# Moving PSUM copies, a bias copy and low parts within the engines' queues of a graph network kernel

**Profile.** How to read it: one execution, slowest core, us unless ns; L and a number is a source line. 1 busy time by engine, 2 the same in 40 slices (tenths; PEclk the granted TensorE clock), 3 DMA queues, 4 the chain that set the end, 5 groups by cost and what they waited for, 6 DMA issues and landing times.

```text
span 307.3 us, 4664 instructions
## 1 busy us (share of the span) xinstructions
PE 295.5 (96%) x1410; PEld 237.7 (77%) x1410; DVE 232.1 (76%) x644; ACT 175.6 (57%) x375; POOL 24.0 (8%) x49
## 2 busy tenths in 40 slices
PE   8969899999999999999999999999999999999991
PEld 5757678788887778888888878888888777888871
DVE  2796877968969996448968998438968999335794
ACT  2975754678875443268865633259884743215444
POOL 3100000000000240000000060000000051000112
PEclk9999999999999999999999999999999999999998
DMA  7503234501104326302203134502200033400002
GB/s 257 196 0 106 103 136 140 203 18 63 59 34 106 127 79 198 143 0 68 68 34 102 68 115 161 202 0 68 68 34 34 21 115 139 136 0 0 6 31 102
DMA packets 12256, 27.23 MB, mean 89 GB/s; under 512 B 1362, under 2 KB 2132, under 8 KB 12116
## 3 DMA queue, kind: packets, MB, share of 16 engines
q1 hardware_dynamic: 11956, 26.03, 25.0%
q10 hardware_dynamic: 288, 1.05, 1.0%
HBM read 22.88 MB, written 4.19 MB: 88 GB/s over the span
## 4 chain that ended last, share of the span: by engine, by line
PE 82%; DVE 10%; issue 2%; ACT 2%; DMA 1%; POOL 1%; POOLq 0%; DVEq 0%; ACTq 0%
PE bank L328 80%; PE bank L550 2%; DMA x<-xt_dram 1%; PE bank L381 1%; DVE H L1159 1%; DVE cw_lo L1033 1%; DVE first L1185 1%; ACT H L649 1%; POOL rstd L922 1%; DVE V_lo L1094 1%; DVE xr L1390 0%; DVE xr L1395 0%; ACT hn L842 0%; DVE EF L1080 0%; DVE EF L1076 0%
## 5 line engine op out<-in xcount | busy, mean ns | idle before, releaser
L328 PE MATMUL bank<-V_hi,cw_hi 128*128 128x512 f32 x160 | 67.2, 420 | 3.3 <-ACT bank L719 3.3
L328 PE MATMUL bank<-V_hi,cw_lo 128*128 128x512 f32 x160 | 63.7, 398 | 0.0
L328 PE MATMUL bank<-V_lo,cw_hi 128*128 128x512 f32 x160 | 63.6, 398 | 0.0
L328 PE MATMUL bank<-x_hi,w_hl 128*128 128x512 f32 x120 | 44.2, 409 | 0.0
L328 PEld LDWEIGHTS bank<-V_hi,cw_hi 128*128 128x128 f32 x160 | 30.2, 188 | 10.9 <-issue 3.6
L328 PEld LDWEIGHTS bank<-V_hi,cw_lo 128*128 128x128 f32 x160 | 30.0, 188 | 7.7
L328 PE MATMUL bank<-c_hi,w_hl 128*128 128x512 f32 x96 | 35.4, 396 | 0.0
L328 PEld LDWEIGHTS bank<-V_lo,cw_hi 128*128 128x128 f32 x160 | 30.1, 188 | 6.8
L328 PE MATMUL bank<-m_hi,w_hl 128*128 128x512 f32 x96 | 35.2, 399 | 0.0
L719 ACT ACTIVATE bank<-bank 128x512 f32<-128x512 f32 x24 | 13.5, 581 | 31.9 <-PE bank L328 18.6
L328 PEld LDWEIGHTS bank<-x_hi,w_hl 128*128 128x128 f32 x120 | 22.6, 188 | 5.0
(11 more groups left out here) (136 smaller groups left out, 585.4 us busy)
## 6 DMA issues: line engine op xcount, KB each, us to landing
adj<-adj_dram SPq DMA_DIRECT2D x16, 512.0 KB, 4.9
x<-xt_dram SPq DMA_DIRECT2D x16, 256.0 KB, 3.2
xn<-xn_dram SPq DMA_DIRECT2D x16, 256.0 KB, 4.4
out_dram<-xn SPq DMA_DIRECT2D x15, 256.0 KB, 2.1
xr<-xt_dram SPq DMA_DIRECT2D x12, 256.0 KB, 3.6
xn<-wcv_dram SPq DMA_DIRECT2D x1, 1024.0 KB, 7.4
xr<-xt_dram ACTq DMA_DIRECT2D x1, 768.0 KB, 5.7
EF<-wsm_dram SPq DMA_DIRECT2D x1, 512.0 KB, 3.2
```

The lines of the kernel that those rows point to most:

```text
L328: return nc.tensor.matmul(out, lhs, rhs, start=start, stop=stop, skip_group_check=True)
```

**Timings so far.**

| what | value |
|---|---|
| median of three runs | 309.54 us (308.80 to 311.34) |
| profiled execution, its own time | 309.11 us |
| span of the profiled execution | 307.3 us |
| TensorE matmul busy | 295.5 us (96%) |
| VectorE busy | 232.1 us (76%) |
| ScalarE busy | 175.6 us (57%) |
| matmul share of the chain that ended last | 82% |
| TensorE waiting for ScalarE's PSUM copies | 3.3 us, in 2 waits |

**Computes.**

```python
h = relu(bn1(conv1d(xc, conv1_w, 0)))
h = bn2(conv1d(h, conv2_w, 8))                    # 17 taps
x_conv = relu(h + xc)
s = x @ w_se.T + b_se                             # three values a node
dist = sq[:, :, None] + sq[:, None, :] - 2.0 * einsum('bnd,bmd->bnm', s, s)
A = exp(-dist) * mask
x_nmp = einsum('bnm,bmd->bnd', A, relu(x @ w_msg.T + b_msg))
gi = concatenate([x_conv, x_nmp]) @ w_ih.T + b_ih # three gates
gh = x @ w_hh.T + b_hh
r, z = sigmoid(gi_r + gh_r), sigmoid(gi_z + gh_z)
out = (1.0 - z) * tanh(gi_n + r * gh_n) + z * x
return layernorm(x + out)
```

**Change tried.** The matmuls and the copies stay the same, and only their places in the queues move. In the setup, ScalarE copies the first shared product into the first side bank ahead of the last four messages, and into the second side bank after two of them. TensorE spreads the bias rows after the second product instead of the first. The copies of the E1 product go ahead of slot F1's high part. The high and low parts of the third pair sum go ahead of the gate weights, and the low part of the first pair sum goes ahead of two bases and a convolution sum; in the loop it goes ahead of two normalisations.

```diff
                 if n == 0:
                     for b in range(6, 8):
                         messages(0, b, True)
+                elif n == 1:
                     keep_bias()
-                elif n == 1:
                     pe.wait_ge(idn_loaded, 16)
                     turn_rows(0, 0, True)
...
-            def shared(g, j, side):
+            def shared(g, j, side, first=False):
 
                 act.wait_ge(conv2_done, NP * g + SHARED[j] + 1)
-                if j == 0 and side == 0:
+                if j == 0 and side == 0 and not first:
                     act.wait_ge(msg_ready, 8 * g + 8)
...
                     slot_high(E1, E_all[:, 1], elow_ready, 1)
-                    shared(g, 0, 0)
-                    shared(g, 0, 1)
                     slot_high(F0, F_one, slot_diff, 1)
...
-                    slot_high(F1, F_one, slot_diff, 2)
                     shared(g, 1, 0)
                     shared(g, 1, 1)
+                    slot_high(F1, F_one, slot_diff, 2)
                     operands(g, 1, True)
...
+                    sums_hi(g, 2)
                     gates_hi()
-                    sums_hi(g, 2)
...
             sum_hi(2)
+            shared(0, 0, 0, True)
+            for b in range(4, 6):
+                message(0, b, True)
+            shared(0, 0, 1, True)
+            for b in range(6, 8):
+                message(0, b, True)
             act.wait_ge(hhr_loaded, 16)
             nc.scalar.activation(w_hi[:, 1, :], w_hhr, ACT.Copy).then_inc(whi_ready, 1)
-            for b in range(4, 8):
-                message(0, b, True)
             keep_bias()
...
                     base(g, 1, first)
+                    sums_lo(g, 0)
                     base(g, 2, first)
                     base(g, 3, first)
                     conv_sum(g, 0, first)
-                    sums_lo(g, 0)
...
+                    sums_lo(g, 2)
                     setup_gates_lo()
-                    sums_lo(g, 2)
...
                 base(g, 3, first)
+                sums_lo(g, 0)
                 normalise(prev, 0)
                 normalise(prev, 1)
-                sums_lo(g, 0)
```

**Predicted.** The prediction took TensorE, busy 96% of the span, as the bound. It summed 0.5 us (second copy earlier) and 0.2 us (gather's wait removed) to 0.7 us: 309.5 - 0.7 = 308.8 us, range 307.6 to 310.2.

**After the run.** The kernel now needs 1.1% less time.

The changed kernel took 306.35 us (306.17 to 306.56, 4 runs) against 309.28 us (308.80 to 311.34, 4 runs) for the kernel before: ratio 0.9885, 95% interval 0.9844 to 0.9927.

A forecast was written before the change was run, and what follows sets the result against it.

The forecast's parts named there:

- No TensorE wait is listed in the loop, so the swap there is worth nothing: Loop's mix stage: moving the pair sum's low part ahead of two normalisations gains 0, since no TensorE wait is listed.
- The second copy: First group's setup: the PSUM copy starting at 33.55 us passes F1's 0.54 us slot, so comes about 0.5 us earlier.
- slot E3's high part: First group's setup, ScalarE: work at 30.32 us, forecast to come at about its old time because VectorE stands in order.
- the first wait: First group's setup: TensorE's 2.39 us wait ending at 21.78; up to 2.7 us removed there, most of it not lasting.
- the late E1 slot: First group's setup: E1's high part moves from 20.50 to about 23.4 us, behind the bias copy that awaits the product.
- The low part of the first group's pair sum: First group's setup: making this low part early removes a later gather's 0.2 us wait.
- The feared slower ending: Late E1 part delays the second PSUM copy over 1.3 us, ending at 310.2 us; slower by over 1% given 0.03.

**Why the prediction was wrong.**

The direction was right, and the size was not: 0.7 us was forecast and 2.9 us measured. The kernel got faster because TensorE, which bounds it, lost waits in two regions. In the profiled executions 1.3 us came up to the fifth product (F0) of the first group (0.1 us of it only because that execution began sooner), 0.4 us at the first group's gather, 0.1 us in small shifts between, and 1.0 us at one gather in each of the three loop groups, together 2.8 us.

**"No TensorE wait is listed in the loop, so the swap there is worth nothing" was the step that failed worst.** VectorE made two normalisations (2.13 us) ahead of the low part of a pair sum for which TensorE's gather had to wait, since that gather overwrites the PSUM bank that the low part is made from. That low part came 0.28 us too late in the second group: 0.51 us lay between two matmul starts that otherwise follow every 0.23 us, and the gather's own matmuls then ran 0.94 us instead of 0.86 us to the next set. By the rows' modelled ends the idle time was 0.12 us, and the list of waits did not have it. Two signs were there: the kernel before had an idle 0.52 us on the weight loads, and its critical chain left TensorE's unbroken run at 112.2 us in the second group, where the changed kernel's runs on for 40.9 us. With this swap alone, the first group's two copy waits unchanged at 2.39 and 0.87 us, TensorE made up 0.34, 0.34 and 0.30 us in the three groups, and three of the four executions in which the clock did not fall took about 308.0 us, where the kernel before took 309.0 (the fourth waited 1.86 us for its first loads).

The Trainium skill says on its page Perfetto Trace Analysis, section "Tensor Engine Instruction (MATMUL, LD_WEIGHTS)", that the profiler estimates a matmul's end rather than observing it. The trace agrees: rows of 0.39 us follow one another every 0.23 us, so an end overlaps the next start by 0.16 us and hides that much of a wait.

**The second copy was sized at 0.5 us earlier and came 1.3 us earlier.** The copy now passes slot F1's high part (0.54 us), as forecast. What failed is the claim that the work ahead of it, slot E3's high part, would come at its old time. It came 0.78 us earlier (29.54 instead of 30.32). In the kernel before TensorE's late restart had held up both engines that stand ahead of it: VectorE stood 2.26 us for TensorE's transposes before it could set up the second half of the distance rows at 26.10, and ScalarE stood 1.02 us for TensorE's distances before the weights copies at 29.35. With the first wait gone the transposes came 2.7 us and the distances 1.8 us earlier. VectorE's difference for E3 then ended at 29.51 instead of 30.18, and ScalarE began those weights at 28.49. The forecast followed the late E1 slot down the queue, but not the waits that this slot replaced.

By time, with the first two copies put back behind the messages and the rest as changed, the five shorter executions took 307.07 us in the median, 0.7 us more than the changed kernel. With slot F1's high part put back alone, TensorE's wait grew from 1.36 to 1.91 us, and the six executions in which the clock did not fall took 306.64 us in the median, 0.3 us more.

**The low part of the first group's pair sum was priced by the wait that it had, 0.2 us.** Its worth is set by when TensorE now arrives. With it put back alone, TensorE waited 0.91 us at that gather and the kernel took 307.1 us, 0.75 us more. Without it the earlier copies would have lost most of what they gave.

**The rest of the forecast held.** TensorE went on with the second product at 19.01 us (19.1 was estimated), E1's high part moved to 23.07 (23.4 estimated), and of the first wait's 2.4 us only part lasted: a wait of 0.81 us for the distances' operands is new, and the second copy's wait grew from 0.87 to 1.36 us. The feared slower ending needed that copy to come later; it came earlier.

**The clock was in no term.** With the first copies put back the profiled execution had TensorE idle for 2.39 us, and its granted clock was then at 0.50 (1.2 GHz) for about 3.4 us, so that the product there took 5.14 us instead of 3.61. Executions of the kernel before lay near 309.0 us or near 310.5 us (14 of 25 at 310.0 or more, 4 of 12 in the other comparison). Every one of the 18 long ones has a mean granted clock of 0.988 to 0.991, every one of the 19 others 0.993 to 0.995; a fall like the one in the trace takes by estimate 3.4 x 0.5 / 308 = 0.0055 off the mean, which accounts for that difference. With the wait filled by idle matmuls none of 10 passed 309.8 us, and none of the changed kernel's eight passed 306.75 us, all at 0.993 or more. So the change also takes away a loss of about 1.5 us that struck half of the executions. Where in the long executions the clock fell was not traced, and the 2.8 us above holds without it. The first wait is not the only place: with the early copies kept and slot F1's high part put back, four of ten executions were long again, at 0.989 to 0.992. Late loads also lengthen some executions: one with the loop's swap alone waited 1.86 us for x, at a mean clock of 0.997.

The Trainium skill says on its page TensorE: Matmul & The Clock Gate, section "What's actually happening", that the array's clock is gated by how busy the engine has been recently, at half rate after idling. The trace with the 0.50 stretch agrees with the half rate, though the fall came about 1.5 us after TensorE had gone on working. The traces of the kernel before and of the loop's swap alone, with the same wait of 2.39 us, kept 1.00; so the wait makes the fall possible, not sure.

**What to carry to other kernels.**

Where TensorE is the bound, read gaps by the distance between matmul starts and by the idle time of the weight loads; small gaps below the list of waits count once for every turn of a loop. Price a reordered wait by following every engine that the old wait held up, and take moves together when one only pays once another has made its consumer early. Ahead of a consumer that bounds the kernel, put a short producer before work that nobody waits for. Where times fall into two clumps, compare executions of like mean clock: here that showed a gain of 1.0 us that the medians hid.

**What the runs showed of the hardware that was not expected.**

After the same 2.39 us of TensorE idling, the granted clock stayed at 1.00 in two traced executions and fell to 0.50 in another, which cost 1.5 us on a product of 3.6 us (5.14 against 3.61). At 0.50 two 512-column matmuls started 0.42 us apart (23.65 and 24.07), at 1.00 they start every 0.23 us. The fall did not come with the idle time itself but about 1.5 us after TensorE had gone on working at 21.34 us. For the kernel before, the mean granted clock of an execution tells without a trace which kind it was: 0.988 to 0.991 in all 18 long executions, 0.993 to 0.995 in all 19 others. With the first copies put back the two kinds touch, at 0.992.
